# A graph network on one core: the prelude's rank products, list groups and last-sum transfers rearranged

## The chip, the cores and the metric

One core of a Trainium2 chip runs the whole kernel in one launch. The metric is device time in microseconds: the median of several runs, smaller is better.

## The reference

1250 nodes with 1024 features pass through four graph layers over the same 20000 edges (sorted by target `dst`, each with a source `src` and one of 8 types). Ahead of each layer stands a layer norm with relu, and each layer's result is added to `x`. Only the first layer is touched by the change:

```python
h = relu(layernorm(x))
h = h * rsqrt(mean(h**2) + 1e-6) * rms_w @ W_down      # 1250 x 256
xl, xr = h @ Wl, h @ Wr                                  # 4 heads of 64
e = einsum(leaky_relu(xl[src] + xr[dst]), att)           # edges and self loops
alpha = softmax of e over the edges of one target
x = x + segment_sum(alpha * xl[src], dst) @ W_up
```

The other three are an attention layer over sources, a relational layer with 8 weights of 1024x1024 and a gate, and a normalised sum over neighbours. They take from about 865 us on.

## The kernel before

The first layer is three phases with a barrier of all engines between them. Inside a phase every engine runs a program of its own in its written order and waits on counting semaphores; nothing reorders it.

**`nodes_phase`** does two things interleaved. (1) It turns the edge list into tiles of 128 places, grouped by blocks of 32 targets (`NS` = 40 blocks, `CA` = 170 columns of entries, `LS` = 208 tiles). `subblocks` marks which entry is in which block (`inside`, 128 x 40 x 170, fp16). TensorE then computes for each block and entry a rank, as four products per block: a running count down the partitions, two carries from earlier columns (`tot16`) and the block's base (`base16`). They are gathered three blocks to a bank (`WG` = 14 groups, a ring of `WB` = 4 banks). `ranks` on VectorE multiplies each bank by `inside` into the big tile `prod` and at the end sums all 40 blocks with one reduction (L432). From the place come `slot16` and `tile16` of each entry. (2) The 10 node tiles of 128 rows go through layer norm, the product with `W_down` (`LayerNormRelu.turn`, `part_hi`, `part_lo`, `product`), a transposition and the product with `Wl` and `Wr`, in a software pipeline of `NT + 4` = 14 turns. Between these, VectorE makes 43 list groups of four columns each (`put`): two one-hot tiles `in_tile` (128x832) and `in_slot` (128x512), and `in_slot` times the source number and times the target number (`put_src`, `put_dl`). TensorE sums each group into bank 7 with eight products (`list_group`). Two buffers `u = g % 2` stand between the two engines, four groups go into each turn from the second on, after that turn's layer norm work. `blocks_of_edges` and `places_of_edges` prepare another edge list that is used much later; they run on VectorE ahead of the node loop, with products of their own on TensorE. GpSimd has nothing to do in this phase after a few constants.

At the end VectorE copies the sums out (`dls16`, `lsrc`) and spreads `dls16` into the one-hot tile `oh` (128x208x32), L556.

**`softmax_phase`** gathers `xl[src]` by 208 indirect transfers of GpSimd (L708), makes the logits, a running maximum and the sums of each tile (`hist`), in 52 steps of 4 tiles. Its VectorE program begins with constants and `mask` from `oh` (L764).

**`up_phase`** reads for each of the 40 blocks the last running sum out of `hist` into `tab`. These are the last-sum transfers: each is a number loaded from `last` into a register and a transfer of 128 rows of 260 bytes at that index, 20 issued by SyncE (L895) and 20 by ScalarE (L910), ahead of all else on these queues. Then come 52 steps `m` that count source and target pairs: one-hot tiles on VectorE (`one_hots`, L941 and L943), four products into banks 4 to 7 on TensorE, four copies on ScalarE (L918), one transfer by SyncE (L898). At step `FIRST - 3` = 11 VectorE waits for all of `tab` and divides by the denominators; from step 14 on, every third step carries a node tile through the product with `W_up` (`turn`, `up`, `up_add`).

Of the kernel before, what the change touches and what calls it, by code (L numbers as in the profile page):

```python
# [12 lines left out]
P = 128  # L13
# [11 lines left out]
EP = 125  # L25
# [202 lines left out]
def nodes_phase(nc, a, t, cst, X, ps, keep, st):  # L228

    with Phase(nc) as ctx:  # L230
# [3 lines left out]
        def sem(name):  # L234
# [3 lines left out]
        ln = LayerNormRelu(ctx, nc, "n0", ps)  # L238
# [18 lines left out]
        prod = sb("prod", [P, NS, CA])  # L257
# [8 lines left out]
        in_slot, in_tile = sb("in_slot", [P, 2, 4, P], F16), sb("in_tile", [P, 2, 4, LS], F16)  # L266
        halves = prod[:, NT + 2:NT + 10, :].rearrange("p k c -> p (k c)")[:, 0:8 * P].bitcast(F16).rearrange("p (a u i n) -> p a u i n", a=2, u=2, i=4)
        put_src, put_dl = halves[:, 0, :, :, :], halves[:, 1, :, :, :]
        dls16 = sb("dls16", [P, LS], F16)
# [3 lines left out]
        places = prod[:, 0:NT, 0:EC]  # L273
# [20 lines left out]
            "r_inside", "r_totals", "r_totals_copied", "r_sizes", "r_quads", "r_first", "r_places", "r_banks_read"))  # L294
        s_put, s_listed = sem("puts_ready"), sem("listed")
# [5 lines left out]
        WB = 4  # L301
        block = ctx.enter_context(nc.Block())
# [23 lines left out]
        def _(pool):  # L326
# [6 lines left out]
            nc.gpsimd.iota(along_i[:, :], pattern=[[1, AL]], base=0, channel_multiplier=0).then_inc(s_iota, 1)  # L333

        @block.scalar
        def _(act):
# [8 lines left out]
            for b in range(-1, NT + 3):  # L345
# [22 lines left out]
                if 0 <= b - 3 < NT:  # L368
                    c = b - 3
                    act.wait_ge(s_xlmm, c + 1)  # L370
                    if c >= XB:
                        act.wait_ge(s_tab[c % XB], 32 * (c // XB))
# [5 lines left out]
        def _(dve):  # L378
# [6 lines left out]
            def subblocks():  # L385
# [3 lines left out]
                link(nc.vector.tensor_copy(along16[:, :], along_i[:, :]))  # L389
                link(nc.vector.tensor_scalar(live[:, :], row_i[:, :], float(EP), None, ALU.is_lt))  # L390
                link(nc.vector.tensor_scalar(steps[:, :], along16[:, 0:LS], float(P), None, ALU.mult))
# [11 lines left out]
            def first_tiles():  # L403
# [9 lines left out]
                nc.vector.tensor_scalar(base16[:, :], ps[1][:, 64:64 + NS], float(P), None, ALU.mult).then_inc(s_based, 1)  # L413
# [10 lines left out]
            def ranks():  # L424
                for g in range(WG):
                    ks = range(3 * g, min(3 * g + 3, NS))
                    n = len(ks) * CA
                    dve.wait_ge(s_where, g + 1)
# [54 lines left out]

            def put(g):

                cs, u = GROUPS[g], g % 2
# [1787 lines left out]
```

## Time and profile before

| what | value |
|---|---|
| median of 3 runs (lowest to highest) | 3086.51 us (3076.1 to 3086.78) |
| the profiled execution: its own time, its span | 3077.39 us, 3075.7 us |
| PE (TensorE) busy | 2516.6 us, 82% |
| DVE (VectorE) busy | 1737.8 us, 57% |
| ACT (ScalarE) busy | 1012.1 us, 33% |
| POOL (GpSimd) busy | 830.2 us, 27% |
| `nodes_phase`, `softmax_phase`, `up_phase` end near | 338, 680, 860 us |

The profile is one execution on the chip, times in us from the span's start. PEld is the weight load of TensorE. A row of the timeline gives start, duration, engine, line, operation and tiles, and in brackets the idle time before it and who ended it. A row of groups gives a count, the busy time, the mean of one in ns and the idle time before.

### The profile page before, as it was taken

What the parts mean: (1) busy time and instruction counts of PE and PEld (TensorE: products, weight loads), DVE (VectorE), ACT (ScalarE), POOL (GpSimd) and SP (SyncE); (2) the same over time, 40 slices, a digit from 0 to 9 for tenths busy, and PEclk for the clock granted to TensorE, in tenths of its full rate; (3) what the DMA queues carried; (4) which work ended last, traced back from release to release, by engine and by line L of the source; (5) the groups of instructions that cost most, each with busy time, mean ns of one, the idle gap of its engine ahead of it and who ended that gap; (6) DMA issues with size and microseconds to landing.
All of it is one profiled execution on the core that took longest, in us unless ns stands there. A gap on an engine that the chain in (4) does not pass through costs nothing. (4 is left out here: it accounts for less than half of the span.)

```text
span 3075.7 us, 38275 instructions
## 1 busy us (share of the span) xinstructions
PE 2516.6 (82%) x13652; PEld 1931.0 (63%) x13652; DVE 1737.8 (57%) x2766; ACT 1012.1 (33%) x1986; POOL 830.2 (27%) x790
## 2 busy tenths in 40 slices
PE   4465566624969889798999999999999998898989
PEld 2344355512446567676777787777777766676877
DVE  5767899987941199433232234444445776666331
ACT  0221255514444442411222234333333444322210
POOL 0000477710055077000000023333333555500000
PEclk9777688856989999899999999999999999999999
DMA  3000355524345422342212145545554566555023
GB/s 96 0 16 21 104 152 146 144 27 129 101 144 141 139 48 75 127 151 76 83 69 83 69 155 165 168 157 180 166 161 152 176 185 182 171 181 212 1 99 122
DMA packets 199300, 367.16 MB, mean 119 GB/s; under 512 B 36364, under 2 KB 97539, under 8 KB 198983
## 3 DMA queue, kind: packets, MB, share of 16 engines
q1 hardware_dynamic: 147248, 223.69, 21.8%
q0 software_dynamic: 47904, 137.89, 16.6%
q10 hardware_dynamic: 3958, 3.14, 0.5%
q8 instruction: 109, 1.79, 0.2%
q14 instruction: 81, 0.66, 0.1%
HBM read 266.96 MB, written 96.14 MB: 118 GB/s over the span
## 5 line engine op out<-in xcount | busy, mean ns | idle before, releaser
L1561 POOL DMA_INDIRECT r_got<-t_y,r_meta x392 | 383.1, 977 | 1064.3 <-DMA t_y<-r_y 598.3
L1858 PE MATMUL bank<-r_w_hi,r_hT_hi 128*128 128x512 f32 x1600 | 636.0, 398 | 27.4 <-DVE r_w_lo L1653 23.2
L1859 PE MATMUL bank<-r_w_lo,r_hT_hi 128*128 128x512 f32 x1600 | 625.7, 391 | 0.0
L1860 PE MATMUL bank<-r_w_hi,r_hT_lo 128*128 128x512 f32 x1600 | 625.7, 391 | 0.0
L1710 DVE SCALAR_TENSOR_TENSOR r_got<-r_got,r_weigh,r_g_hi 128x512 fp32r<-128x512 f32 x392 | 273.2, 749 | 195.6 <-ACT r_g_hi L1601 194.5
L1858 PEld LDWEIGHTS bank<-r_w_hi,r_hT_hi 128*128 128x128 f32 x1600 | 301.7, 189 | 103.6 <-DVE r_w_lo L1653 24.6
L1860 PEld LDWEIGHTS bank<-r_w_hi,r_hT_lo 128*128 128x128 f32 x1600 | 301.6, 189 | 64.4
L1859 PEld LDWEIGHTS bank<-r_w_lo,r_hT_hi 128*128 128x128 f32 x1600 | 302.1, 189 | 59.5
L708 POOL DMA_INDIRECT m_gl<-t_xl,lsrc x208 | 224.3, 1078 | 395.1 <-POOLq L66 332.0
L1601 ACT ACTIVATE r_g_hi<-r_got,r_weigh 128x512 fp32r<-128x512 f32 x392 | 257.8, 715 | 178.3 <-PE bank L1828 125.8
L1222 POOL DMA_INDIRECT t_list<-rec,cell x160 | 212.5, 1328 | 334.2 <-issue 241.1
L1585 ACT ACTIVATE r_y<-bank 128x512 f32<-128x512 f32 x160 | 95.3, 595 | 391.3 <-PE bank L1860 391.3
L1653 DVE TENSOR_TENSOR r_w_lo<-r_stage,r_w_hi 128x512 fp32r<-128x512 f32 x160 | 106.8, 691 | 166.6 <-ACT r_w_hi L1579 166.4
L1827 PE MATMUL bank<-r_g_hi,r_one_hot 128*128 128x512 f32 x392 | 165.1, 421 | 26.0 <-DVE r_got L1710 25.4
L1828 PE MATMUL bank<-r_got,r_one_hot 128*128 128x512 f32 x392 | 154.1, 393 | 0.0
L1579 ACT ACTIVATE r_w_hi<-r_stage 128x512 fp32r<-128x512 f32 x160 | 99.1, 631 | 109.5 <-DMA r_stage<-in_L_gnn_weight_dram 65.3
L1020 PE MATMUL bank<-u_one_c,u_one_r 128*128 128x320 f16 x208 | 56.7, 354 | 93.0 <-DVE u_one_c L943 56.1
L1827 PEld LDWEIGHTS bank<-r_g_hi,r_one_hot 128*128 128x128 f32 x392 | 73.7, 188 | 78.7 <-DVE r_got L1710 58.9
L613 PE MATMUL bank<-e_in_tile,e_prod 128*128 128x208 f16 x170 | 53.5, 347 | 75.6 <-DVE e_prod L495 75.6
L1720 DVE TENSOR_TENSOR x<-x,bank 128x512 f32 x98 | 67.3, 687 | 74.8 <-PE bank L1828 72.6
L1591 ACT ACTIVATE r_ohT<-bank 128x512 bf16<-128x512 f32 x49 | 29.3, 597 | 227.5 <-PE bank L1808 227.5
L1209 DVE CUSTOM_DVE_ANT_0 a_prod<-h,a_vec 128x1024 f32<-128x1024 f32 x20 | 24.6, 1229 | 138.5 <-ACT h L1199 138.2
(367 smaller groups left out, 4398.8 us busy)
## 6 DMA issues: line engine op xcount, KB each, us to landing
t_y<-r_y SPq DMA_DIRECT2D x160, 256.0 KB, 2.1
r_stage<-in_L_gnn_weight_dram SPq DMA_DIRECT2D x128, 256.0 KB
t_tiles<-u_pairs SPq DMA_DIRECT2D x52, 320.0 KB, 2.5
a_c_in<-t_tiles SPq DMA_DIRECT2D x128, 130.0 KB
m_xrq<-t_xr SPq DMA_DIRECT2D x208, 64.0 KB
t_x<-x SPq DMA_DIRECT2D x20, 512.0 KB, 6.0
t_counts<-a_c_out SPq DMA_DIRECT2D x64, 100.0 KB
q_p<-t_counts SPq DMA_DIRECT2D x10, 640.0 KB
```

The costliest lines, as they stand in the source:

```text
L708: pool.indirect_dma_start(out=gl[:, n % NG, i, :], out_offset=None, in_=t["xl"][:, :], in_offset=bass.IndirectOffsetOnAxis(ap=lsrc[:, 4 * ...
L1222: pool.indirect_dma_start(out=t["list"][:, :], out_offset=bass.IndirectOffsetOnAxis(ap=keep["cell"][0:EP, c:c + 1], axis=0), in_=keep["rec ...
L1561: pool.indirect_dma_start(out=got[:, slot, :].bitcast(F32), out_offset=None, in_=t[f"y{f}"][:, :], in_offset=bass.IndirectOffsetOnAxis(ap= ...
L1579: nc.scalar.activation(w_hi[:, n % KD, :], stage[:, n % WS, :], ACT.Copy).then_inc(s_whi, 1)
L1601: nc.scalar.activation(g_hi[:, j, :], got[:, slot, :].bitcast(F32), ACT.Copy, scale=weigh[:, e:e + 1]).then_inc(s_ghi, 1)
L1653: nc.vector.tensor_tensor(w_lo[:, n % KD, :], stage[:, n % WS, :], w_hi[:, n % KD, :].bitcast(F32), ALU.subtract).then_inc(s_wlo, 1)
L1710: nc.vector.scalar_tensor_tensor(out=got[:, slot, :], in0=got[:, slot, :].bitcast(F32), scalar=weigh[:, e:e + 1], in1=g_hi[:, j, :].bitcas ...
L1827: nc.tensor.matmul(ps[4 + n % 2][:, :], lhs, g_hi[:, j, :], start=(j == 0), stop=False)
L1828: last = nc.tensor.matmul(ps[4 + n % 2][:, :], lhs, got[:, (n % 2) * QT + j, :], start=False, stop=(j == QT - 1))
L1858: nc.tensor.matmul(ps[s % 4][:, :], hT_hi[:, k, rows], w_hi[:, k, :], start=(k == 0), stop=False)
L1859: nc.tensor.matmul(ps[s % 4][:, :], hT_hi[:, k, rows], w_lo[:, k, :], start=False, stop=False)
L1860: last = nc.tensor.matmul(ps[s % 4][:, :], hT_lo[:, k, rows], w_hi[:, k, :], start=False, stop=(k == KD - 1))
```

## The change

- **Merged rank products.** The running counts of a group's three blocks are one product of 510 columns instead of three of 170. The product with `base16` is gone: the base stands in partition 127 of `tot16[:, 0]`, and `tri_on` is `tri` with that row set to 1. `ranks` becomes `rank(g)`: VectorE adds each group's products into `acc` (128x510), one multiply and one add per group, and the reduction over 40 blocks is gone. The scaling of the `W_down` rows 3 to 7 stands between the groups.
- **List groups.** VectorE makes only `in_tile` and `in_slot`; GpSimd makes `put_src` and `put_dl`. The ring has 6 buffers instead of 2.
- **Interleaving.** The node loop has four steps in each turn, with one list group in each from turn 0 on; TensorE sums a group one turn after VectorE made its one-hots. `blocks_of_edges` and the parts of `places_of_edges` (`block_sizes`, `block_quads`, `block_places`) move from before the loop to the ends of turns 0 to 7. The layer norm's transposes use one pair of banks instead of two (`deep=1`). The fill of `xlt` with ones goes to GpSimd.
- **`oh`** is made at the start of `softmax_phase`, in two parts (tiles 0 to 15, then the rest).
- **Last-sum transfers.** SyncE issues the first 12, one ahead of each step's tile transfer; GpSimd issues the other 28; ScalarE none. The wait for `tab` comes at step 13, and the node tiles at steps 16, 18, 21, 24, ... 49.

```diff
-        ln = LayerNormRelu(ctx, nc, "n0", ps)
+        ln = LayerNormRelu(ctx, nc, "n0", ps, deep=1)
...
+            nc.gpsimd.memset(xlt[:, :, :], 1.0).then_inc(s_ones, 1)
+            for g, cs in enumerate(GROUPS):
+                n, r, cut = len(cs), g % RING, slice(cs[0], cs[-1] + 1)
+                pool.wait_ge(s_spot, g + 1)
+                nc.gpsimd.tensor_tensor(put_src[:, r, 0:n, :], in_slot[:, r, 0:n, :], src16[:, cut].unsqueeze(2).to_broadcast([P, n, P]), ALU.mult).then_inc(s_put, 1)
+                nc.gpsimd.tensor_tensor(put_dl[:, r, 0:n, :], in_slot[:, r, 0:n, :], dl16[:, cut].unsqueeze(2).to_broadcast([P, n, P]), ALU.mult).then_inc(s_put, 1)
...
-                dve.wait_ge(s_ranked, WG)
-                link(nc.vector.tensor_reduce(place[:, :], prod[:, :, :].rearrange("p k c -> p c k"), axis=AX.X, op=ALU.add))
...
+                ins = nc.vector.tensor_tensor((acc if g == 0 else prod)[:, 0:n], ps[2 + g % WB][:, 0:n],
+                                              inside[:, 3 * g:3 * g + n // CA, :].rearrange("p k c -> p (k c)"), ALU.mult)
+                ins.then_inc(s_ranked, 1)
+                if g > 0:
+                    dve.wait_ge(s_ranked, g + 1)
+                    link(nc.vector.tensor_tensor(acc[:, 0:n], acc[:, 0:n], prod[:, 0:n], ALU.add))
...
-                if g >= 2:
-                    dve.wait_ge(s_listed, g - 1)
+                if g >= RING:
+                    dve.wait_ge(s_listed, g - RING + 1)
...
-                nc.vector.tensor_tensor(put_src[:, u, 0:n, :], in_slot[:, u, 0:n, :], src16[:, cut].unsqueeze(2).to_broadcast([P, n, P]), ALU.mult)
-                nc.vector.tensor_tensor(put_dl[:, u, 0:n, :], in_slot[:, u, 0:n, :], dl16[:, cut].unsqueeze(2).to_broadcast([P, n, P]), ALU.mult).then_inc(s_put, 1)
...
+                for step in range(4):
...
+                    if todo < min(len(GROUPS), puts_by(b, step)):
+                        put(todo)
+                        todo += 1
+                if b == 0:
+                    blocks_of_edges()
...
-                for k in range(3 * g, min(3 * g + 3, NS)):
+                ks = range(3 * g, min(3 * g + 3, NS))
+                nc.tensor.matmul(ps[2 + g % WB][:, 0:len(ks) * CA], tri[:, 0:P], inside[:, ks[0]:ks[-1] + 1, :].rearrange("p k c -> p (k c)"), start=True, stop=False)
+                for k in ks:
...
-                    nc.tensor.matmul(where, tri[:, 0:P], inside[:, k, :], start=True, stop=False)
-                    nc.tensor.matmul(where, tot16[:, 0, k:k + 1].to_broadcast([P, P]), tri[:, 0:CA], start=False, stop=False)
-                    nc.tensor.matmul(where, base16[0:1, k:k + 1].to_broadcast([1, P]), unit[0:1, 0:CA], start=False, stop=False)
...
+            for t0, t1 in ((0, EARLY), (EARLY, LS)):
+                nc.vector.tensor_tensor(oh[:, t0:t1, :], cst["along16"][:, 0:SB].unsqueeze(1).to_broadcast([P, t1 - t0, SB]),
+                                        keep["dls16"][:, t0:t1].unsqueeze(2).to_broadcast([P, t1 - t0, SB]), ALU.is_equal).then_inc(s_oh, 1)
+            dve.wait_ge(s_oh, 2)
...
-        FIRST, EVERY = 14, 3
+        FIRST = 16
+        STEPS = [FIRST + 11 * k // 4 for k in range(NT + 3)]
+        MINE = 12
...
+            for s in range(MINE, NS):
+                n = nc.gpsimd.value_load(last[0:1, s:s + 1], min_val=0, max_val=LS - 1)
+                pool.dma_start(tab[:, s, :], hist[:, bass.ds(n, 1), :].rearrange("p n d -> p (n d)")).then_inc(s_tab_g, 16)
...
-            for s in range(1, NS, 2):
-                n = nc.scalar.value_load(last[0:1, s:s + 1], min_val=0, max_val=LS - 1)
-                act.dma_start(tab[:, s, :], hist[:, bass.ds(n, 1), :].rearrange("p n d -> p (n d)")).then_inc(s_tab, 16)
```

## Rows read from the trace of the kernel before

**Rows 1.** Windows by stage; busy us of each engine, clock, DMA share, GB/s.

```profile
0.00:345.00 345.00, 174.38 (x1050) 129.60 (x1050) 240.25 (x415) 59.16 (x122) 9.06 (x22) 0.78 0.11 35
```

**Rows 2.** Timeline of VectorE in the rank stage: start, us, line, operation [idle before].

```profile
44.21 0.69 DVE L429 TENSOR_TENSOR e_prod<-bank,e_inside 128x510 f32<-128x510 f32 x1 [1.47 <-PE bank L587]
...
46.38 0.69 DVE L429 TENSOR_TENSOR e_prod<-bank,e_inside 128x510 f32<-128x510 f32 x1 [1.47 <-PE bank L587]
...
60.42 12.71 DVE L432 TENSOR_REDUCE e_place<-e_prod 128x170 f32<-128x6800 f32 x1
```

**Rows 3.** Timeline of VectorE from the ranks to the node loop.

```profile
74.86 0.24 DVE L442 CAST e_dst_f<-e_dst 128x160 f32<-128x160 int32 x1
...
81.12 0.70 DVE L167 BATCH_NORM_STATS2 parts<-x 128x6 f32<-128x512 f32 x1
...
96.77 0.17 DVE L172 TENSOR_SCALAR var<-mv 128x10 f32<-128x10 f32 x1
...
112.95 0.15 DVE L525 TENSOR_SCALAR e_meansq<-e_sumsq 128x1 f32<-128x1 f32 x1
```

**Rows 4.** Timeline of VectorE in one turn of the node loop.

```profile
175.95 0.69 DVE L127 TENSOR_TENSOR n_lo<-bank,n_hi 128x512 fp32r<-128x512 f32 x1 [3.08 <-ACT n_hi L120]
...
181.09 0.43 DVE L543 TENSOR_TENSOR e_xd_lo<-bank,e_xd_hi 128x256 fp32r<-128x256 f32 x1 [2.29 <-ACT e_xd_hi L367]
...
181.44 1.01 DVE L490 TENSOR_TENSOR e_in_tile<-along,e_tile 128x832 f16<-128x832 f16 x1
...
184.30 1.02 DVE L490 TENSOR_TENSOR e_in_tile<-along,e_tile 128x832 f16<-128x832 f16 x1
...
196.13 0.69 DVE L127 TENSOR_TENSOR n_lo<-bank,n_hi 128x512 fp32r<-128x512 f32 x1 [3.08 <-ACT n_hi L120]
```

**Rows 5.** Groups of instructions of the first 345 us: busy us, mean ns.

```profile
L490 DVE TENSOR_TENSOR e_in_tile<-along,e_tile 128x832 f16<-128x832 f16 x42 | 42.8, 1018 | 0.0
...
L492 DVE TENSOR_TENSOR e_in_slot<-along,e_slot 128x512 f16<-128x512 f16 x42 | 28.8, 686 | 0.0
```

**Rows 6.** Timeline of VectorE at the end of the first phase and the start of the next.

```profile
330.42 7.08 DVE L556 TENSOR_TENSOR oh<-along,e_dls 128x6656 f16<-128x6656 f16 x1
...
348.15 1.29 DVE L770 TENSOR_TENSOR m_w<-bank,m_gl 128x512 f32<-128x512 f32 x2 [4.69 <-DMA m_gl<-t_xl,lsrc]
```

**Rows 7.** Timeline of GpSimd (POOL) in the softmax phase.

```profile
341.50 2.08 POOL L708 DMA_INDIRECT m_gl<-t_xl,lsrc  x1 [0.30 <-issue]
...
359.65 0.95 POOL L708 DMA_INDIRECT m_gl<-t_xl,lsrc  x1 [0.30 <-issue]
...
423.65 1.46 POOL L708 DMA_INDIRECT m_gl<-t_xl,lsrc  x1 [0.30 <-issue]
```

**Rows 8.** Timeline of VectorE at the same moments.

```profile
341.57 1.90 DVE L764 TENSOR_SCALAR m_mask<-oh 128x6656 bf16<-128x6656 f16 x1
...
359.38 1.28 DVE L770 TENSOR_TENSOR m_w<-bank,m_gl 128x512 f32<-128x512 f32 x2
...
423.06 1.22 DVE L781 TENSOR_TENSOR m_w<-m_w,att 128x1024 f32<-128x1024 f32 x1
```

**Rows 9.** Groups of GpSimd over the whole span.

```profile
L2108 POOL DMA_DIRECT2D f_c<-t_counts x10 | 5.4, 620 | 294.8 <-POOLq L66 294.8
...
L2179 POOL IOTA cst_pads<- 128x588 int32 x1 | 1.8, 1761 | 0.4 <-PEq L2166 0.4
...
L2190 POOL TENSOR_SCALAR_AFFINE_SELECT tri<-tri 128x170 f16<-128x170 f16 x1 | 0.3, 328 | 0.0
```

**Rows 10.** Timeline of SyncE's queue at the start of the up phase.

```profile
681.73 23.49 SPq L895 DMA_DIRECT2D u_tab<-hist  x20
```

**Rows 11.** Timeline of VectorE in the up phase.

```profile
708.18 0.69 DVE L941 TENSOR_TENSOR u_one_r<-along,u_row 128x512 f16<-128x512 f16 x1 [14.60 <-PE bank L1020]
...
720.10 0.69 DVE L941 TENSOR_TENSOR u_one_r<-along,u_row 128x512 f16<-128x512 f16 x1 [5.82 <-PE bank L1020]
...
730.12 0.20 DVE L975 TENSOR_SCALAR u_den<-u_tab 128x40 f32<-128x40 f32 x1
```

More of the change, by code:

```diff
@@ L500, in _, with scaled @@
             dve.wait_ge(s_rms, 16)
-            for k in range(KD):
+            def scaled(k):
                 dve.wait_ge(wd.loaded[k % wd.slots], 16 * (k // wd.slots + 1))
@@ L505, in _ @@
                     wd.part_lo(dve, k - 1)
-                if k == 2:
-                    first_tiles()
+            for k in range(3):
+                scaled(k)
+            first_tiles()
+            for g in range(WG):
+                rank(g)
+                if 3 <= g < KD:
+                    scaled(g)
             wd.part_lo(dve, KD - 1)
-            ranks()
-            blocks_of_edges()
+            ranks_end()
             for b in range(NT):
@@ L648, in _ @@
-                while todo < min(len(GROUPS), 4 * b):
-                    list_group(todo)
-                    todo += 1
+                for step in range(4):
+                    if step == 0 and b < NT:
+                        ln.turn(pe, ident[:, :], b)
+                    if step == 1 and 0 <= b - 1 < NT:
+                        c = b - 1
+                        if c >= 1:
+                            pe.wait_ge(s_xd, c)
+                        ln.product(pe, c, wd.hi, wd.lo, [ps[4][:, 0:HID]], HID)
+                    if step == 2 and 0 <= b - 2 < NT:
+                        c = b - 2
+                        pe.wait_ge(s_xd, c + 1)
+                        if c >= 1:
+                            pe.wait_ge(s_xdlo, c)
+                        for k in range(HK):
+                            last = nc.tensor.transpose(ps[5][:, k * P:(k + 1) * P], xd[:, c % 2, k * P:(k + 1) * P], ident[:, :])
+                        last.then_inc(s_xdT, 1)
+                    if step == 3 and 0 <= b - 3 < NT:
+                        c = b - 3
+                        if c == 0:
+                            pe.wait_ge(s_wl_lo, 1)
+                        pe.wait_ge(s_xdlo, c + 1)
+                        if c >= 1:
+                            pe.wait_ge(s_lin, c)
+                            pe.wait_ge(s_xl, 2 * c)
+                        for k in range(HK):
+                            for x_, w_, first_, end in ((xd_hi, wlr_hi, k == 0, False), (xd_hi, wlr_lo, False, False), (xd_lo, wlr_hi, False, k == HK - 1)):
+                                last = nc.tensor.matmul(ps[6][:, :], x_[:, c % 2, k, :], w_[:, k, :], start=first_, stop=end)
+                        last.then_inc(s_xlmm, 1)
+                    if todo < min(len(GROUPS), puts_by(b - 1, step)):
+                        list_group(todo)
+                        todo += 1
```

235 lines of the change are left out of this document (118 added, 117 removed).

## The prediction

> **What bounds the kernel now.** The windows by stage come first. In the first 345 us no engine is full: VectorE is busy for 240 us, TensorE for 174 us, GpSimd for 9 us [rows 1]. From there to the end the change touches only the start of the softmax phase and the up phase, so I read three places, and for each which wait ends last.
>
> The rank stage is set by TensorE. VectorE takes one bank of 510 columns every 2.17 us, 0.69 us of work and 1.47 us of waiting for TensorE, and after the last bank it sums `prod` for 12.71 us [rows 2]. Then VectorE alone sets the time: it goes through `blocks_of_edges` (74.86 to 81.12), the statistics of ten tiles (to 96.77) and `places_of_edges`, and only at 112.95 does the node loop begin on it [rows 3].
>
> In the loop a turn takes 20.18 us (175.95 to 196.13). VectorE waits 3.08 us and 2.29 us in it for ScalarE, which waited for TensorE; TensorE in its turn can't begin the next layer norm step before it has summed the last list group of the turn before. A put takes 2.86 us (181.44 to 184.30), four of them 11.4 us [rows 4]. So the loop is a ring: VectorE's puts, TensorE's last group, transposition, ScalarE's copy, VectorE again. The phase ends on VectorE with the 7.08 us of `oh`; the next phase's first real work starts at 348.15, after 4.69 us of waiting for gathered rows [rows 6].
>
> In the up phase SyncE needs 23.49 us to issue its 20 last-sum transfers [rows 10]; ScalarE issues its 20 in the same stretch and copies nothing meanwhile, so VectorE stands for 14.60 us behind TensorE at 708.18 and reaches the division by the denominators at 730.12 [rows 11].
>
> **The rank stage.** The bank of group 5 was taken at 44.21, so the first was ready near 44.21 - 5 x 2.17 = 33.4 [rows 2]. After the change TensorE needs seven products for a group instead of twelve; in proportion 1.26 us instead of 2.17. VectorE needs a multiply and an add, 0.69 us each by the row of the multiply, with some 0.04 us of hand-over behind each: 1.46 us a group, more than TensorE's 1.26, so VectorE sets the pace. 13 x 1.46 + 0.7 = 19.7 us. The scaling of five weight tiles, which was done ahead of the banks, now stands between them; 128x256 elements twice are about one 0.69 us row, 3.4 us, and the last two short adds 0.8 us. End: 33.4 + 19.7 + 3.4 + 0.8 = 57.3, against 60.42 + 12.71 = 73.1: 16 us less. The node tiles are loaded by SyncE behind the last weight tile, whose slot is now freed about 7 us later. They were in use only from 81 us and are now from 59; this costs nothing unless the eight transfers need over 15 us, which I price at nothing, at most 5.
>
> **Up to the loop.** `blocks_of_edges` (6.3 us) goes into turn 0. Of the stretch from 97.6 to 112.95 only 0.6 us stay, so 14.7 us leave: some 11 us of work into turns 1 to 7, 1 us of fill to GpSimd, and the rest was waiting. The loop begins at 112.95 - 16 - 6.3 - 14.7 = 76. Filling the pipe costs about what one turn waits now, 5.5 us [rows 4].
>
> **The loop.** A put loses two of its four instructions on VectorE. What stays is `in_tile`, 1.02 us, and `in_slot`, 0.69 us [rows 5], 1.6 us when they overlap, so VectorE's work in a turn falls from 20.18 - 5.5 = 14.7 us to 14.7 - 4 x 1.25 = 9.7 us. The other two instructions are now GpSimd's, 85 in full length, and their price t is not in the trace. Below, GpSimd won't beat VectorE's 0.69 us for the same shape [rows 5]. The nearest rows are the select over 170 elements, one input, 0.33 us, and the iota over 588 elements at 1.76 us [rows 9]. In proportion 512 elements are 0.99 us at the select's rate and 1.53 us at the iota's. I take 1.15 us, a little over the select's, because there are two inputs, and keep 0.69 and 1.53 as ends. The Trainium skill (GPSIMD Engine Reference, 3.1 Elementwise — side-by-side cycle accounting) gives 4497 ns for a sum of 2048 elements; a quarter of it, an estimate, is 1.12 us, by which the sum below would be 2.5 us smaller.
>
> Do the two engines work at the same time? A gather of GpSimd that starts while VectorE reads from a bank takes 0.95 us (359.65, beside 359.38). One that starts under the multiply of two SBUF tiles by VectorE takes 1.46 us: it starts at 423.65, the multiply ends at 424.28, and the gather ends 0.83 us after that. One under the 1.90 us of `mask` takes 2.08 us, from 341.50 to 343.58, and `mask` ends at 343.47 [rows 7, 8]. So GpSimd's reads of SBUF wait for VectorE's instructions of these kinds, and both instructions of a put are of the kind with two SBUF inputs. Then they and GpSimd's products can't overlap: 1.02 + 0.69 + 2 x 1.15 = 4.0 us for a group, 42.5 groups 170 us, and about 5 us for the other such instructions. With nothing lost between them the last product is done at 76 + 5.5 + 175 = 257, and the last turns of the pipe take 9 us (now 6.3 us from the last put, and the groups are summed a turn later): 266.
>
> What the rows don't show is whether VectorE also waits for GpSimd. The rule of the Trainium skill (SBUF — State Buffer, Who interferes with whom) is that whichever starts first holds the shared ports for its whole instruction; the rows agree for the one order and show nothing of the other. By that rule alone the phase's end would be at 293, by the rows alone at 266, the total 3022 or 2995 in place of the 3009 below.
>
> If VectorE too stands behind each product, then its other work of a turn (about 2.7 us: `part_lo`, the linear part, `xd_lo`) isn't covered by products, since none is left over: up to 10 x 2.7 = 27 us more, 293. I take the middle, 280, for what ended at 330.42 - 0.6 = 329.8 [rows 6]: 50 us less. This is the step that speaks against the change: 56 us of VectorE's work are removed, and the loop itself is only 217 - 204 = 13 us shorter; the rest comes from its earlier start. TensorE was busy for half of the phase [rows 1], has no more to do in the loop than before, and does not set it. The larger ring takes away the wait for the group before last.
>
> **The start of softmax.** `oh` was 7.08 us on the path, and is now behind the barrier, where VectorE had 4.69 us of waiting; 2.4 us stay exposed, 4.7 us are won. If the gathers, which start under it, are held up as the one at 341.50 was, all 4.7 are lost. After this VectorE has no idle time there, so a shift carries through.
>
> **The up phase.** ScalarE copies from the start, so the 14.60 us and the 5.82 us wait behind it should go. VectorE would then reach the division at 730.12 - 20.4, plus two more steps of 2.0 us (five from 720.10 to 730.12) that now lie ahead of it: 713.7 [rows 11]. There it waits for GpSimd's 28 transfers. GpSimd's plain transfers took 5.4 us for ten [rows 9], SyncE's with a register load 23.49 / 20 = 1.17 us each [rows 10]. I take 1.35 us for register load and transfer on GpSimd, above SyncE's since GpSimd makes its own descriptors: 28 x 1.35 = 38 us, ready at 720. Gain 730.1 + 4.0 - 720 = 14 us. At 0.9 us each it is the full 20 us, at 1.8 us it is 2. SyncE's twelve, 1.17 us each, lie in the gaps of its steps of 2.0 us. The node tiles at 2.75 instead of 3 steps gain nothing: VectorE's work is the same.
>
> **Sum.** 50 + 4.7 + 14 = 69 us. Against the profiled execution's own 3077.4 us (its span and 1.7 us around it) that is 3009; the median of the runs shown is 9 us above that execution and would give 3018. I predict 3014.
>
> **Rivals.** (a) VectorE doesn't wait and GpSimd is quick, or the exclusion is only partial: a turn is then 9.7 us of VectorE and some 2.3 us of waiting, 12 us; 76 + 5.5 + 10.75 x 12 + 11 (moved work that isn't covered) + 9 = 230, 50 us earlier: 2959 to 2968. For it: the rows show only short holds of GpSimd; against it: each of the three agrees with an exclusion. (b) t is at the iota's rate, 1.53 us: 85 x 0.38 = 32 us more, 3046. (c) The other side: GpSimd becomes the bound in the loop at a price that eats the gain. 69 / 85 = 0.81, so from t = 1.96 us nothing is won, and from 2.15 us it is slower by over 0.5%; at 2.5 us 115 us more, 3129. For it: the iota's 3.0 ns per element without any input; against it: the select's 1.9 ns with one. (d) The last-sum part does nothing, since GpSimd's transfers are as late as ScalarE's were: 12 us more inside the first case, 3026.
>
> **How the numbers follow.** 0.5% or 15 us is about what a measurement of this kernel can tell from no change. The main case has 0.62 (with d, 0.15 of it), (a) 0.18, (b) 0.12, (c) 0.05, and 0.03 are left for a gain near zero. The main case's own range is 2985 to 3040. The range reaches down into (a) and up past (b): 2955 to 3055. Faster 0.91, same 0.03, slower 0.06.
>
> **What would show it.** The reduction L432 gone and the statistics beginning near 59; the loop's first `part_lo` near 81; GpSimd's products near 1.15 us when alone, and VectorE's `in_tile` or `in_slot` with gaps or lengths beyond 1.02 and 0.69 us where products run; turns of 16 to 18 us; `lsrc` copied near 280; the division in the up phase 10 to 20 us nearer to its phase's start. The prediction is wrong most of all if the products of GpSimd take far from 1.15 us or run freely beside VectorE.

## The result, and the profile after

| | before | after |
|---|---|---|
| median of 4 runs (lowest to highest) | 3085.84 us (3076.1 to 3086.78) | 2986.94 us (2974.96 to 2991.64) |
| the profiled execution: its own time, its span | 3077.39 us, 3075.7 us | 2974.96 us, 2972.9 us |

The ratio is 0.9681 [0.9646, 0.9715]: the change makes the kernel about 98 us faster by the ratio (98.9 us between the medians). Forecast were 3014 us and a range of 2955 to 3055.

All stages are read from the timeline by the same marks: the first `meansq` (loop begins), the copy of `lsrc` (loop ends), the first `m_w` of softmax, `u_srcf` (up phase begins), `u_den` (its division), and the `var` of the next layer norm (first layer done).

| mark, us | before | after | moved by |
|---|---|---|---|
| loop begins | 112.95 | 76.13 | -36.8 |
| loop ends (its length) | 330.14 (217.2) | 249.32 (173.2) | -80.8 |
| first `m_w` | 348.15 | 268.26 | -79.9 |
| up phase begins | 681.50 | 600.44 | -81.1 |
| division, after the phase's begin | 48.6 | 36.9 | -11.7 in the phase |
| first layer done | 865.32 | 769.54 | -95.8 |
| from there to the end | 2210.4 | 2203.4 | -7.0 |

(The division comes two steps of the up phase later in the program than before, at step 13 instead of 11, so its row and the phase's 14.7 us aren't the same measure.) The last row is code that the change doesn't touch. In a second profiled execution of the same changed kernel (below) it took 2214.0 us, so its 7 us are the spread between executions; the marks ahead of it agreed within 1.6 us. The change is worth the 95.8 us, and I compare the kernels below by these marks as well as by their ratios.

The rank stage, on VectorE's timeline of the changed kernel:

```profile
50.64 0.69 DVE L443 TENSOR_TENSOR e_prod<-bank,e_inside 128x510 f32<-128x510 f32 x1
51.36 0.69 DVE L448 TENSOR_TENSOR e_acc<-e_acc,e_prod 128x510 f32<-128x510 f32 x1
52.09 0.69 DVE L443 TENSOR_TENSOR e_prod<-bank,e_inside 128x510 f32<-128x510 f32 x1
...
54.98 0.34 DVE L452 TENSOR_TENSOR e_place<-e_acc 128x170 f32<-128x170 f32 x1
...
57.05 0.69 DVE L167 BATCH_NORM_STATS2 parts<-x 128x6 f32<-128x512 f32 x1
```

No row has idle time in brackets: here a group takes 1.45 us (50.64 to 52.09) and VectorE sets the pace, where before TensorE did at 2.17 us [rows 2]. The 12.71 us reduction is gone, two adds of 0.33 us stand for it.

The loop, first the windows (loop of before, then of after). The columns are: window, its length, busy us (and instructions) of TensorE, its weight load, VectorE, ScalarE and GpSimd, then TensorE's granted clock as a share of full speed, the DMA share and GB/s:

```profile
113.00:330.00 217.00, 128.94 (x724) 102.59 (x724) 152.64 (x254) 44.76 (x93) 0.00 (x0) 0.70 0.05 17
```

```profile
76.00:249.00 173.00, 109.49 (x784) 96.86 (x782) 161.04 (x211) 47.15 (x99) 127.31 (x86) 0.81 0.06 21
```

VectorE was busy for 152.6 of 217 us and is now busy for 161.0 of 173: it has fewer instructions (254, now 211) and more busy time. Its groups say why:

```profile
L518 DVE TENSOR_TENSOR e_in_slot<-along,e_slot 128x512 f16<-128x512 f16 x42 | 56.4, 1343 | 0.0
L516 DVE TENSOR_TENSOR e_in_tile<-along,e_tile 128x832 f16<-128x832 f16 x42 | 56.3, 1339 | 0.0
L127 DVE TENSOR_TENSOR n_lo<-bank,n_hi 128x512 fp32r<-128x512 f32 x20 | 12.8, 678 | 2.6 <-ACT n_hi L120 2.6
L565 DVE TENSOR_TENSOR e_sw<-e_xlt,e_att 128x256 f32<-128x256 f32 x10 | 8.4, 838 | 5.8 <-ACT e_xrt L388 5.8
```

The same `in_tile` and `in_slot` took 1018 and 686 ns [rows 5]. `n_lo`, which reads one input from a bank, has kept its length. And VectorE stands 2.6 us behind ScalarE's `n_hi` in the whole loop, where it was 3.08 us in each turn [rows 4]. Both engines at one place, VectorE and then GpSimd:

```profile
152.26 1.27 DVE L127 TENSOR_TENSOR n_lo<-bank,n_hi 128x512 fp32r<-128x512 f32 x2
153.45 1.72 DVE L516 TENSOR_TENSOR e_in_tile<-along,e_tile 128x832 f16<-128x832 f16 x1
155.09 1.52 DVE L518 TENSOR_TENSOR e_in_slot<-along,e_slot 128x512 f16<-128x512 f16 x1
```

```profile
150.81 1.48 POOL L343 TENSOR_TENSOR e_put_src<-e_in_slot,e_src 128x512 f16<-128x512 f16 x1
152.26 1.03 POOL L344 TENSOR_TENSOR e_put_dl<-e_in_slot,e_dl 128x512 f16<-128x512 f16 x1
153.25 1.03 POOL L343 TENSOR_TENSOR e_put_src<-e_in_slot,e_src 128x512 f16<-128x512 f16 x1
154.25 1.82 POOL L344 TENSOR_TENSOR e_put_dl<-e_in_slot,e_dl 128x512 f16<-128x512 f16 x1
```

GpSimd's product takes 1.03 us beside `n_lo` (152.26). The next one takes 1.03 us as well, though most of it lies beside `in_tile`: it starts first (153.25), and `in_tile`, which starts 0.20 us later, is the one that becomes longer, 1.72 instead of 1.02 us. The product behind it (154.25) starts while `in_tile` runs and takes 1.82. `in_slot` in its turn takes 1.52 instead of 0.69 us, that is 0.83 us of waiting for one product. So each waits for the other, and the one that has started first goes on unhindered. Where nothing else lies between, a group of the changed kernel takes 3.22 us (84.04 to 87.26):

```profile
84.04 1.86 DVE L516 TENSOR_TENSOR e_in_tile<-along,e_tile 128x832 f16<-128x832 f16 x1
85.82 1.52 DVE L518 TENSOR_TENSOR e_in_slot<-along,e_slot 128x512 f16<-128x512 f16 x1
87.26 1.86 DVE L516 TENSOR_TENSOR e_in_tile<-along,e_tile 128x832 f16<-128x832 f16 x1
```

In the kernel before it took 2.86 us with all four instructions on VectorE [rows 4]. At such a place the move to GpSimd makes a group slower.

The start of softmax on VectorE, and the gather of GpSimd under it:

```profile
249.32 0.36 DVE L594 CAST lsrc<-bank 128x208 int32<-128x208 f32 x1
...
253.09 0.06 DVE L813 MEMSET m_run<- 128x1 f32 x1 [3.22 <-PEq L66]
...
255.32 7.16 DVE L820 TENSOR_TENSOR oh<-along,dls 128x512 f16<-128x512 f16 x2
262.52 1.89 DVE L823 TENSOR_SCALAR m_mask<-oh 128x6656 bf16<-128x6656 f16 x1
268.26 1.29 DVE L829 TENSOR_TENSOR m_w<-bank,m_gl 128x512 f32<-128x512 f32 x2 [3.85 <-DMA m_gl<-t_xl,lsrc]
```

```profile
255.61 1.25 POOL L763 DMA_INDIRECT m_gl<-t_xl,lsrc  x1 [0.30 <-issue]
257.16 7.37 POOL L763 DMA_INDIRECT m_gl<-t_xl,lsrc  x1 [0.30 <-issue]
264.84 0.94 POOL L763 DMA_INDIRECT m_gl<-t_xl,lsrc  x1 [0.30 <-issue]
```

A gather that takes 0.94 us took 7.37 us under `oh` and `mask`; it ends at 264.53, just behind `mask` (264.41). `m_w` still waits 3.85 us for gathered rows, where it was 4.69 us [rows 6], and the barrier shows 3.22 us, since the last transfers of `xl` and `xr` (issued at 249.15 and 249.51, in the median 1.7 and 2.1 us from issue to landing) are no longer covered by `oh`.

The up phase, VectorE's `u_den` and the first and last of 28 transfers of GpSimd:

```profile
637.31 0.20 DVE L1036 TENSOR_SCALAR u_den<-u_tab 128x40 f32<-128x40 f32 x1 [4.76 <-DMA u_tab<-hist]
```

```profile
601.91 0.59 POOL L967 DMA_DIRECT2D u_tab<-hist  x1 [1.35 <-issue]
...
634.80 0.53 POOL L967 DMA_DIRECT2D u_tab<-hist  x1 [0.57 <-issue]
```

(634.80 - 601.91) / 27 = 1.22 us on average from one to the next. The waits of 14.60 and 5.82 us [rows 11] are gone, and the last transfers of GpSimd are what the division waits for.

### The profile page after: what moved, and what is told of

Same layout as the page of the kernel before. It is cut to its first block and busy times, and to the rows that moved or that the text cites. A ratio compares the mean times of both kernels' runs of the same rounds, so it can differ in the third digit from the quotient of the medians.

```text
span 2972.9 us, 38216 instructions
## 1 busy us (share of the span) xinstructions
PE 2479.2 (83%) x13580; PEld 1920.1 (65%) x13580; DVE 1727.7 (58%) x2697; ACT 1013.1 (34%) x1986; POOL 983.1 (33%) x905
## 5 line engine op out<-in xcount | busy, mean ns | idle before, releaser
L1081 PE MATMUL bank<-u_one_c,u_one_r 128*128 128x320 f16 x208 | 57.3, 365 | 77.4 <-DVE u_one_c L1003 63.5
```

## The experiments

Four things were open: what VectorE's 0.83 us are and what they cost, what the 44 us come from by which the loop is shorter, whether each other part has the price that the forecast gave it, and whether more is to be had. In all kernels below the parts that aren't named are those of the changed kernel.

**1. The products back on VectorE.**

```diff
-                pool.wait_ge(s_spot, g + 1)
-                nc.gpsimd.tensor_tensor(put_src ...); nc.gpsimd.tensor_tensor(put_dl ...)
...
+                dve.wait_ge(s_spot, g + 1)
+                nc.vector.tensor_tensor(put_src ...); nc.vector.tensor_tensor(put_dl ...)
```

> The changed kernel, but VectorE makes both products of each list group again; ring, four steps and all else stay. Theory one (VectorE and GpSimd exclude each other, so GpSimd's products only take the place of VectorE's): VectorE needs 2.86 us for a group as before the change against the 3.22 us that two groups of the changed kernel stand apart under contention, but has no other work covered: a turn of about 14.7 us against 13.5 us, the sums copied out 12 to 15 us later (at 261 to 264), the median near 3000. Theory two (the gain of the loop is the work taken off VectorE, 42.5 x 1.25 = 53 us): 40 to 53 us slower than the changed kernel, near 3030 or more.

Measured: 2991.57 us, ratio 0.9726 [0.971, 0.9742]. The loop took 179.19 us instead of 173.19, first layer done at 778.30.

```profile
L511 DVE TENSOR_TENSOR e_in_tile<-along,e_tile 128x832 f16<-128x832 f16 (+1 forms) x43 | 43.2, 1004 | 0.0
...
L517 DVE TENSOR_TENSOR e_put_dl<-e_in_slot,e_dl 128x512 f16<-128x512 f16 (+1 forms) x43 | 29.2, 678 | 0.0
L513 DVE TENSOR_TENSOR e_in_slot<-along,e_slot 128x512 f16<-128x512 f16 (+1 forms) x43 | 29.2, 678 | 0.0
```

The move of 86 products to GpSimd is worth 6 us of the 44. That is half of the 12 to 15 us that were expected if the engines exclude each other, and far from the 40 to 53 us of the other theory. The account: one product more on VectorE lengthens a group by 0.61 us, 86 of them are 52.5 us. The changed kernel pays in longer instructions: `in_tile` and `in_slot` were busy for 56.3 + 56.4 us (with the short last group, 56.9 + 57.7), here 43.2 + 29.2, so 42.2 us, and 4.2 us in `e_sw` (8.4 instead of 4.2). 52.5 - 46.4 = 6.1.

**2. The up phase undone** (the function as it was before).

```diff
-        FIRST = 16
-        STEPS = [FIRST + 11 * k // 4 for k in range(NT + 3)]
-        MINE = 12
+        FIRST, EVERY = 14, 3
...
+            for s in range(1, NS, 2):
+                n = nc.scalar.value_load(last[0:1, s:s + 1], min_val=0, max_val=LS - 1)
+                act.dma_start(tab[:, s, :], hist[:, bass.ds(n, 1), :].rearrange("p n d -> p (n d)")).then_inc(s_tab, 16)
```

> The changed kernel with the up phase as before (20 transfers each by SyncE and ScalarE ahead of all else, node tiles every third step). Theory: the phase is 14.7 us longer, as the two traces differ, and nothing of it is made up for later: median near 3001, the division again about 48 us after the phase's start. Rival: part of it is returned in the phases behind it (they were 7 us shorter in the changed kernel's trace): then 20 us or more slower, or under 10.

Measured: 2998.27 us, 0.9745 [0.9728, 0.9761]. The division comes 49.59 us after the phase's begin (36.87 in the changed kernel), and the phase takes 15.9 us longer (601.34 to 786.35, against 600.44 to 769.54). This undoes the transfers and the spacing of the node tiles together. The two waits are back:

```profile
628.41 0.69 DVE L1001 TENSOR_TENSOR u_one_r<-along,u_row 128x512 f16<-128x512 f16 x1 [15.01 <-PE bank L1080]
640.91 0.69 DVE L1001 TENSOR_TENSOR u_one_r<-along,u_row 128x512 f16<-128x512 f16 x1 [6.39 <-PE bank L1080]
```

**3. The ranks undone** (four products a block, one multiply a group, the reduction at the end, the scaling ahead; `in_slot`, the puts and two small tiles lie in `prod`'s space, which is free by then).

```diff
+                    nc.tensor.matmul(where, tri[:, 0:P], inside[:, k, :], start=True, stop=False)
+                    nc.tensor.matmul(where, tot16[:, 0, k:k + 1].to_broadcast([P, P]), tri[:, 0:CA], start=False, stop=False)
+                    nc.tensor.matmul(where, base16[0:1, k:k + 1].to_broadcast([1, P]), unit[0:1, 0:CA], start=False, stop=False)
...
+                link(nc.vector.tensor_reduce(place[:, :], prod[:, :, :].rearrange("p k c -> p c k"), axis=AX.X, op=ALU.add))
```

> The changed kernel with the rank products as before (four per block, one reduction at the end, the weight tiles scaled ahead of them). Theory: the statistics begin 17 to 18 us later (near 75) and the whole stage with them, median near 3004. Rival: the later start is hidden because the loop then waits less for ScalarE: under 10 us slower.

Measured: 3002.71 us, 0.9756 [0.974, 0.9773]. The statistics begin at 75.33 instead of 57.05, the loop at 94.41 instead of 76.13, and its length is 172.84: the 18.3 us go through to the end, first layer done at 789.16. What the merged products and the missing reduction are worth apart wasn't run.

```profile
59.59 1.05 DVE L445 TENSOR_TENSOR e_prod<-bank,e_inside 128x510 f32<-128x510 f32 x2 [1.47 <-PE bank L623]
...
60.90 12.70 DVE L450 TENSOR_REDUCE e_place<-e_prod 128x170 f32<-128x6800 f32 x1
```

**4. `oh` back at the end of `nodes_phase`.**

```diff
             dve.wait_ge(s_chain, chain.n)
+            link(nc.vector.tensor_tensor(oh[:, :, :], along16[:, 0:SB].unsqueeze(1).to_broadcast([P, LS, SB]),
+                                         dls16[:, :].unsqueeze(2).to_broadcast([P, LS, SB]), ALU.is_equal))
```

> The changed kernel with the one-hot tile oh made at the end of the nodes phase again. Theory one (the move won nothing, since the gathers that start under oh are held for its 7 us and the barrier has to wait for the last table transfer): from the copy of the sums to the first real work of the softmax phase 18.3 us against 19.2, the same time as the changed kernel within 2 us. Theory two (my prediction): 4.7 us slower.

Measured: 2980.49 us, 0.9682 [0.9666, 0.9698]. From the copy of `lsrc` to the first `m_w` it is 18.66 us (249.97 to 268.63), in the changed kernel 18.94: the move of `oh` is worth nothing. With `oh` back the barrier shows 1.48 us and `m_w` waits 5.38 us for the gathered rows.

**5. The order within a turn.** The products on VectorE as in 1, and all four puts of a turn behind its other work; TensorE's four list groups come behind its other work too.

```diff
-            return 4 * b + step + 1
+            return 4 * b + (4 if step == 3 else 0)
...
-                    if todo < min(len(GROUPS), puts_by(b, step)):
+                    while todo < min(len(GROUPS), puts_by(b, step)):
```

> This is the kernel with both value products back on VectorE, and with the four puts of a turn (and TensorE's four list groups) behind the turn's other work, not one after each of its steps. What the finer order is worth: with it and all four instructions of a put on VectorE the node loop took 179 us (from the first meansq to the copy of the sums), before the change 217. If the order is what saved the 38 us, VectorE must again stand behind ScalarE twice in a turn, and the loop takes 210 to 225 us and the kernel 30 to 45 us longer than with the finer order, a ratio to before of 0.983 to 0.987. If the saving came from the deeper ring or from the block work that went into the turns, the loop stays within 5 us of 179 and the ratio at 0.973.

Measured: 3024.42 us, 0.9818 [0.9797, 0.9838], loop 210.19 us. Against 1 (179.19), the finer order is worth 31.0 us of the loop, with the products on VectorE; with GpSimd's products it wasn't measured. VectorE has the same work (busy for 166.8 us, 166.0 in 1) and stands behind ScalarE again:

```profile
L571 DVE TENSOR_TENSOR e_xd_lo<-bank,e_xd_hi 128x256 fp32r<-128x256 f32 x10 | 4.2, 423 | 33.4 <-ACT e_xd_hi L373 33.4
```

Here only `xd_lo` waits. In the kernel before it was `n_lo` and `xd_lo`, with 28.6 and 29.9 us of idle time ahead of them in the whole loop:

```profile
L127 DVE TENSOR_TENSOR n_lo<-bank,n_hi 128x512 fp32r<-128x512 f32 x20 | 13.6, 690 | 28.6 <-ACT n_hi L120 28.5
L543 DVE TENSOR_TENSOR e_xd_lo<-bank,e_xd_hi 128x256 fp32r<-128x256 f32 x10 | 4.2, 425 | 29.9 <-ACT e_xd_hi L367 29.9
```

The wait at `n_lo` is therefore gone by something that this kernel shares with the changed one (TensorE sums the groups a turn later, the ring of 6, the block work in the turns); which of them wasn't told apart. TensorE's granted clock in the loop goes the same way as the waits, 0.74 here and 0.80 in 1 (0.70 before, 0.81 in the changed kernel), so the 31.0 us may hold what a lower clock costs TensorE in the ring as well; that part wasn't separated. In 1 and the changed kernel the clocks are alike, and the 6 us between them aren't of this kind.

**6. One product on each engine.**

```diff
-                nc.gpsimd.tensor_tensor(put_dl ...)
+                nc.vector.tensor_tensor(put_dl ...)
```

> GpSimd makes put_src, VectorE makes put_dl. If each product of GpSimd takes VectorE's reads away for some 0.83 us, as in the pairs of the changed kernel, a group costs VectorE its own 1.02 + 0.69 + 0.69 us less the overlap, about 2.4 us, and one hold, 3.2 us: as much as with two products on GpSimd (3.2 to 3.4) or with none (3.24). The loop then takes 170 to 180 us and the ratio lies between 0.967 and 0.973. If VectorE doesn't wait for GpSimd but its lengths in the changed kernel come from something that goes with its own rows, VectorE has 27 us more than in the changed kernel and the loop takes about 200 us, the ratio 0.976.

Measured: 2987.41 us, 0.9697 [0.9673, 0.972], loop 179.95 us, as long as with both products on VectorE (179.19). `in_tile` is busy for 61.0 us (43.2 in 1) and `e_sw` for 10.1 (4.2): 23.7 us are paid and 43 x 0.61 = 26.2 are saved, even to 3 us.

**7 and 8. GpSimd beside VectorE, writing or reading.** Both products are on VectorE. GpSimd does two instructions for each group into a spare tile: in 7 a fill, in 8 the product of `in_slot` and `src16`.

```diff
+                pool.wait_ge(s_spot, g + 1)
+                for x in range(2):
+                    pool.wait_ge(s_spare, 2 * g + x)
+                    nc.gpsimd.memset(spare[:, :], 0.0).then_inc(s_spare, 1)          # 7
+                    nc.gpsimd.tensor_tensor(spare[...], in_slot[:, r, 0:n, :], src16[...], ALU.mult).then_inc(s_spare, 1)   # 8
```

> Both products are on VectorE, and GpSimd fills a spare tile twice for each group (128 x 1020 f16, written and nothing read). It tells whether a write by GpSimd takes the ports from VectorE. If only reads of SBUF by GpSimd do that, the loop takes 179 us and the instructions of VectorE have the lengths that they have without GpSimd (1.01, 0.68, 0.69, 0.68). If writes do it too, VectorE's lengths grow by up to 0.8 us for each fill, 86 fills, up to 69 us more.

> Both products are on VectorE, and GpSimd makes a product of its own of the same shape and inputs twice for each group, into a spare tile that nobody reads. If each product holds VectorE for 0.83 us whatever it is for, VectorE has its whole work and 85 holds: 179 + 70 = 249 us for the loop, 70 us more than without them, and the kernel is near the time of the kernel before, a ratio of 0.995. If the two engines share the reads freely, the loop stays at 179 us and the ratio at 0.973. Half of it (a loop near 215 us) would say that about every second product falls into a stretch in which VectorE reads from a bank or waits.

Measured, 7: 2992.93 us, 0.9722 [0.9702, 0.9742], loop 180.67 us; the products on VectorE keep 692 and 684 ns (`put_src`, `put_dl`). 8: 3051.33 us, 0.9912 [0.9891, 0.9932], loop 241.64 us, 62.5 more than in 1. The same three groups in the windows from 77 to 240 us, first of 7 and then of 8:

```profile
L518 DVE TENSOR_TENSOR e_in_tile<-along,e_tile 128x832 f16<-128x832 f16 x42 | 42.6, 1014 | 0.0
L520 DVE TENSOR_TENSOR e_in_slot<-along,e_slot 128x512 f16<-128x512 f16 x42 | 28.7, 684 | 0.0
...
L524 DVE TENSOR_TENSOR e_put_dl<-e_in_slot,e_dl 128x512 f16<-128x512 f16 x41 | 28.1, 684 | 0.0
```

```profile
L525 DVE TENSOR_TENSOR e_put_dl<-e_in_slot,e_dl 128x512 f16<-128x512 f16 x30 | 45.8, 1528 | 0.0
L519 DVE TENSOR_TENSOR e_in_tile<-along,e_tile 128x832 f16<-128x832 f16 x31 | 44.4, 1432 | 0.0
L521 DVE TENSOR_TENSOR e_in_slot<-along,e_slot 128x512 f16<-128x512 f16 x31 | 21.1, 680 | 0.0
```

In these windows 82 fills of 947 ns each leave VectorE's lengths as they are. A product of GpSimd that nobody needs costs it 62.5 / 86 = 0.73 us on average, and 0.84 where it falls on `put_dl` (1528 instead of 684 ns). This is the contention by itself: no data depends on that product, and of VectorE's semaphores only the ring's, which holds nothing up: VectorE's idle time in the loop is 14.9 us, 15.0 in 1. The Trainium skill (SBUF — State Buffer, Who interferes with whom) says that a VectorE instruction with two SBUF inputs contends with a GpSimd instruction that reads SBUF, not with one that only writes it. Both runs agree, 62.5 us and 1.5.

**9. Puts without a second tensor.** One instruction makes a column's row of `put_src` (compare with the slot, times the source), one of `put_dl`, one of `in_tile`; the values come as one number per partition. `in_slot` is gone, GpSimd has no part.

```diff
+                for i, c in enumerate(cs):
+                    nc.vector.tensor_scalar(in_tile[:, r, i, :], along16[:, 0:LS], tile_f[:, c:c + 1], None, ALU.is_equal)
+                for i, c in enumerate(cs):
+                    nc.vector.tensor_scalar(put_src[:, r, i, :], along16[:, 0:P], slot_f[:, c:c + 1], src_f[:, c:c + 1], ALU.is_equal, ALU.mult)
+                for i, c in enumerate(cs):
+                    last_ = nc.vector.tensor_scalar(put_dl[:, r, i, :], along16[:, 0:P], slot_f[:, c:c + 1], dl_f[:, c:c + 1], ALU.is_equal, ALU.mult)
```

> A put without instructions of two SBUF tensors: for each column of the group one compare against a value per partition makes the row of in_tile, and a compare and a multiply in one instruction make the rows of put_src and put_dl. in_slot is gone and GpSimd has no part in it. Twelve short instructions instead of two long ones and two of GpSimd. Short single-input rows took 0.14 us (1 column) to 0.27 us (170 to 208 columns), of which some 0.07 us overlap with the next: 12 x 0.13 to 0.2 = 1.6 to 2.4 us for a group, against 3.2 to 3.4 us in the changed kernel. If VectorE's reads, its own and those that it waits for, are what the loop is made of, the loop falls from 173 us by 43 x 0.8 to 1.7, to 135 to 145 us or to where the chain through ScalarE and TensorE holds a turn (some 11.5 us, 150 us in all): 15 to 30 us less than the changed kernel, a ratio to before of 0.958 to 0.964. If short instructions cost 0.27 us each with nothing overlapped, it is 3.2 us a group and nothing is won, 0.968.

Measured: 2976.41 us, 0.9664 [0.9648, 0.968], loop 165.23 us: 8 us less than the changed kernel, where 28 to 38 were expected, or 23 if the chain through ScalarE and TensorE holds a turn. A group takes 2.51 us (143.08 to 145.59), not 1.6 to 2.4:

```profile
143.08 0.81 DVE L515 TENSOR_SCALAR e_in_tile<-along,e_tile_f 128x208 f16<-128x208 f16 x4
143.81 0.98 DVE L517 TENSOR_SCALAR e_put_src<-along,e_slot_f,e_src_f 128x128 f16<-128x128 f16 x4
144.70 0.98 DVE L519 TENSOR_SCALAR e_put_dl<-along,e_slot_f,e_dl_f 128x128 f16<-128x128 f16 x4
145.59 0.42 DVE L575 TENSOR_TENSOR e_xd_lo<-bank,e_xd_hi 128x256 fp32r<-128x256 f32 x1
```

An `in_tile` row of 208 elements comes every 0.18 us, a compare and multiply of 128 elements every 0.22. Against 1, (2.87 - 2.51) x 43 = 15.5 us should go from the loop, and 14.0 did.

**10. `oh` in 13 pieces** of 16 tiles instead of 2 of 16 and 192.

```diff
-            for t0, t1 in ((0, EARLY), (EARLY, LS)):
+            for t0, t1 in [(x, x + EARLY) for x in range(0, LS, EARLY)]:
```

> The changed kernel makes oh in two instructions, of 16 and 192 tiles; here it is 13 of 16 tiles each. If the gather that took 7.37 us was held by the one long compare, it now slips in after a piece of 0.55 us, the first rows of xl are there when the mask is made, and the first product of the softmax phase comes up to 4 us earlier behind the copy of the sums (19.2 us now, 15 to 17 then): 2 to 4 us less in all, a ratio of 0.967. If the gather waits for something else, the 19.2 us stay and the ratio is the changed kernel's, 0.968.

Measured: 2978.07 us, 0.9676 [0.966, 0.9693]. The third gather takes 1.48 us instead of 7.37, and the first `m_w` follows `mask` without a wait, 16.06 us after the copy of `lsrc` instead of 18.94, though the 13 pieces take 8.10 us and the two took 7.16:

```profile
255.83 8.10 DVE L820 TENSOR_TENSOR oh<-along,dls 128x512 f16<-128x512 f16 x13
263.96 1.90 DVE L823 TENSOR_SCALAR m_mask<-oh 128x6656 bf16<-128x6656 f16 x1
265.90 1.29 DVE L829 TENSOR_TENSOR m_w<-bank,m_gl 128x512 f32<-128x512 f32 x2
```

```profile
257.67 1.48 POOL L763 DMA_INDIRECT m_gl<-t_xl,lsrc  x1 [0.30 <-issue]
```

The rest of the softmax phase is 2.2 us shorter than in the execution of 11 (330.82 against 333.04 us to the up phase's begin) and 1.4 shorter than in the first profile of the changed kernel. In the other runs this stretch lies between 331.6 and 333.8 us, so little of these 2.2 us is told from their spread. First layer done at 766.71, 4.4 us ahead of 11.

**11. The changed kernel again**, beside 9 and 10 on the same chip.

> The changed kernel itself on the same chip as the two others, so that differences of a few microseconds can be told. By its earlier ratio it is at 0.968 of before.

Measured: 2986.78 us, 0.9699 [0.968, 0.9717], loop 173.02 us, first layer done at 771.07.

**12. 9 and 10 together.**

> The changed kernel with single-input puts and with oh in 13 pieces. The two edits lie in different stages, and after each VectorE has no idle time that could swallow the other's gain: the loop took 165.0 us instead of 172.7 with the first, and 16.3 us instead of 19.2 lay between the copy of the sums and the first product of softmax with the second. If the gains add, the first product is made near 257.5 (268.1 in the changed kernel) and the kernel is 11 us below it, a ratio to before of 0.966 less some 3 us, 0.964 to 0.966. If the gathers or the last transfers of xl and xr hold the start of softmax, the first product comes no earlier than 260 and the ratio is that of the first edit alone, 0.966 to 0.967.

Measured: 2968.99 us, 0.9643 [0.9629, 0.9657]. The gains add: loop 164.57 us, first `m_w` at 257.68, first layer done at 759.24, 11.8 us ahead of 11, where 9 alone was 5.6 us ahead and 10 alone 4.4.

```profile
247.61 8.09 DVE L822 TENSOR_TENSOR oh<-along,dls 128x512 f16<-128x512 f16 x13
255.74 1.90 DVE L825 TENSOR_SCALAR m_mask<-oh 128x6656 bf16<-128x6656 f16 x1
257.68 1.29 DVE L831 TENSOR_TENSOR m_w<-bank,m_gl 128x512 f32<-128x512 f32 x2
```

This version beats both kernels: 0.9643 with an interval that ends at 0.9657, against 0.9681 [0.9646, 0.9715] and 0.9699 [0.968, 0.9717] of the changed kernel. Only the second comparison has intervals that don't meet; the marks, 11.8 us apart, and the direction of all its parts speak for it as well.

## Why the prediction was right, and where it was off

The time, 2986.94 us, lies in the range and 27 us under the forecast of 3014. By its steps:

- **Rank stage: right.** Expected were 1.46 us a group and 16 us; the rows show 1.45 us. In 3, undoing it costs 18.3 us. The last add ends at 55.32, forecast 57.3. The cost that I had priced at nothing, the later load of the node tiles, is nothing: the statistics run from 57.05 to 72.66 without a wait.
- **The loop's begin: right, with some luck.** Forecast 76, measured 76.13, first `n_lo` at 78.85 (forecast 81). Two errors of 2 us cancel in it: the ranks ended at 55.3 and not 57.3, and the stretch from the first statistics to the loop lost 12.7 us (31.8 before, 19.1 now) and not 14.7.
- **The price of a product: near.** I took 1.15 us between 0.69 and 1.53; unhindered it is 1.03. The estimate of 1.12 us from the Trainium skill (GPSIMD Engine Reference, 3.1 Elementwise — side-by-side cycle accounting) was nearer than mine.
- **"They and GpSimd's products can't overlap: 4.0 us for a group": this is the term that was mis-sized.** The exclusion is there, and both ways, as 8 and the rows from 152.26 on show. But a product that VectorE waits for costs it 0.83 us, not the whole 1.15 (nor the 1.03 that it takes unhindered), and `in_tile` and `in_slot` overlap by some 0.15 us, which the sum of 4.0 left out. So a group takes 1.55 + 2 x 0.83 = 3.22 us where it is at its worst. And not each is waited for in full: the longer instructions add up to 46.4 us, as much as 46.4 / 0.84 = 55 full waits for 86 products. Products that kept their 1.03 us without a cost lie beside `n_lo`, which reads a bank, and beside the reduction into `dst_f` (at 194.53 and 195.53). On average `in_tile` and `in_slot` keep VectorE busy for 1.34 + 1.34 us a group, some 2.5 without their overlap.
- **"Up to 10 x 2.7 = 27 us more, I take the middle, 280": the wrong frame.** I had summed the exclusive instructions of both engines and asked how much of VectorE's other work comes on top. The runs show a simpler sum: VectorE is the bound, its own work of all kinds and its waits for products are 161 us busy, and 12 us are idle. A product beside VectorE's bank-reading work (`n_lo`) costs neither engine anything: 1.03 us, and `n_lo` keeps its length. That the exclusion goes both ways therefore didn't bring the end to 293, as I had worked out for that case.
- So the loop ended at 249.3, between my main case (280) and rival (a) (230), 19 us from (a) and 31 from the main case: "the exclusion is only partial" was the better half of that rival, not because the engines work side by side, but because a wait is shorter than a product and not every product is waited for. That the time still lies inside the main case's own range, by 2 us (2986.94, and 2985 is its lower end), with this mark missed by 31 us, is luck: `oh` erred by 5.6 us the other way. Seven of the nine turns from one `meansq` to the next take 11.5 to 15.6 us, and two, into which most of the other edge list's work went, 22.8 and 20.8; forecast were 16 to 18, and 12 in (a).
- **Where the gain comes from: my account was half right.** I wrote that the removed 56 us (by my own 1.25 us a group it is 53) give only 13 us of loop and the rest comes from the earlier start. The start gives 36.8 us and the loop 44.0. Of the 44, the runs give 6 to the move to GpSimd (1), 31 to the finer order (5 against 1), and 7 to what 5 still has over the kernel before. The parts were taken out one after the other, in this order; in another order their shares may differ. The finer order had no term of its own in my sum: I had seen the ring of waits (3.08 + 2.29 us a turn) and let it vanish behind what I took for a loop bound by the exclusion.
- **`oh`: the caveat was the case.** Forecast -4.7 us, "if the gathers, which start under it, are held up ... all 4.7 are lost". The gather was held for 7.37 us and 0.9 us were lost; 4 and 10 show both sides of it. The row that told it was [rows 7], the gather under `mask`, and it should have been the main case.
- **Up phase: right.** Forecast 14 us with the division at 38.5 us after the phase's begin; measured 14.7 us and 36.9, at 1.22 us a transfer instead of 1.35. Undone in 2: 15.9 us. Rival (d) is out.
- Rivals (b) and (c) needed products of 1.53 and 1.96 us. Their length under contention, 1504 and 1515 ns on average, is near (b)'s, but the loop isn't bound by GpSimd: it is busy for 127 of 173 us.

Against the forecast's 69 us the marks show 95.8: 30.8 more in `nodes_phase`, 5.6 less at `oh` (0.9 lost instead of 4.7 won), 0.7 more in the up phase, 1.2 more in the softmax steps between. Together 27.

## What to carry to other kernels

Before work goes from VectorE to GpSimd, sort VectorE's instructions by where their inputs lie: in this kernel a GpSimd product beside those with two SBUF inputs cost VectorE more (0.83 us) than it took off it (0.61), and something was won only where it ran beside other work, above all work that reads a bank. (`mask`, with one SBUF input, made a gather of GpSimd take 2.08 us instead of 0.95 [rows 7, 8], so one input alone is no safe sign.) Where an engine waits for others in each turn of a pipeline and has other work that depends on none of them, put that work between its steps first: here that was worth five times the move to another engine. A long two-input instruction of VectorE that is put in front of gathers should be cut into pieces, so that each gather waits for one piece.

## What the runs showed of the hardware that I had not expected

- An indirect gather of GpSimd (0.94 us unhindered) stood for 7.37 us under a two-input compare of 7.16 us and a mask, and 1.48 us under pieces of some 0.6 us.
- A product of GpSimd (128x512, fp16) takes 1.03 us unhindered, but holds VectorE for 0.83: some 0.2 us of it are not in the hold. GpSimd's fill of 128x1020 fp16 (947 ns) holds nothing.
- Twelve short single-input instructions (2.51 us) replace two long compares and two long products (2.87 us on one engine, 3.22 on two), though each has 128 or 208 elements a partition only: 0.18 us for a compare of 208, 0.22 for a compare and multiply of 128.
- Transfers that GpSimd issues with an index from a register came every 1.22 us, near SyncE's 1.17 [rows 10]. VectorE made two-input one-hots (`one_r`, `one_c`) nearly without a break meanwhile, and the transfer instructions kept 0.53 us: they weren't held as the gathers were.
